# Linear attention over 16 images: dividing the queries instead of the outputs, and running both stages in one unrolled pipeline

**Profile.** How to read it: one execution, slowest core, us unless ns; L and a number is a source line. 1 busy time by engine, 2 the same in 40 slices (tenths; PEclk the granted TensorE clock), 3 DMA queues, 4 the chain that set the end, 5 groups by cost and what they waited for, 6 DMA issues and landing times.

```text
span 1580.6 us, 40846 instructions
## 1 busy us (share of the span) xinstructions
PE 1520.4 (96%) x11992; PEld 1186.5 (75%) x11992; DVE 1149.1 (73%) x2211; ACT 804.1 (51%) x1480; POOL 274.7 (17%) x134
## 2 busy tenths in 40 slices
PE   4999999999999999999999999999999999999998
PEld 3768778687786877768677786877868778687776
DVE  7787686867769677696776868677686776967635
ACT  2555454545545455554555545555454554555543
POOL 1221120211203112021220302113031120312200
PEclk8999999999999999999999999999999999999999
DMA  6747173572736628275471744717366272663502
GB/s 195 151 107 184 55 189 103 132 187 48 190 81 159 159 70 195 53 183 136 98 186 47 190 116 121 187 49 187 93 146 173 66 185 68 165 154 80 133 0 107
DMA packets 337517, 202.57 MB, mean 128 GB/s; under 512 B 271456, under 2 KB 271712, under 8 KB 337504
## 3 DMA queue, kind: packets, MB, share of 16 engines
q1 hardware_dynamic: 336144, 202.15, 51.7%
q10 hardware_dynamic: 1360, 0.27, 0.1%
HBM read 68.16 MB, written 67.11 MB: 86 GB/s over the span
## 4 chain that ended last, share of the span: by engine, by line
PE 58%; issue 17%; DVE 16%; DMA 4%; DVEq 3%; SPq 2%; ACT 0%; ACTq 0%
PE ps L748 7%; PE ps L749 6%; PE ps L750 6%; PE ps L729 6%; PE ps L730 6%; PE ps L731 6%; DVE work L562 5%; DVE xs L577 4%; DVE xn L550 4%; PE ps L770 3%; PE ps L771 3%; PE ps L772 2%; PE ps L760 2%; PE ps L759 2%; PE ps L758 2%
## 5 line engine op out<-in xcount | busy, mean ns | idle before, releaser
L264 POOL TENSOR_TENSOR xsp<-xn,xsp 128x1024 f32 (+1 forms) x127 | 273.7, 2155 | 1202.9 <-ACT xsp L299 1202.8
L326 ACT ACTIVATE work<-ps,rden 128x256 f32<-128x256 f32 x512 | 214.6, 470 | 318.0 <-DVE rden L571 316.9
L557 DVE SCALAR_TENSOR_TENSOR klo<-ps,khi 128x512 f16<-128x512 f32 x256 | 176.8, 691 | 225.9 <-ACT khi L306 225.3
L550 DVE TENSOR_SCALAR xn<-xs,gmean,grstd 128x512 f32 (+1 forms) x254 | 297.8, 1213 | 26.1 <-issue 25.8
L306 ACT ACTIVATE khi<-ps 128x512 f16<-128x512 f32 x256 | 152.6, 596 | 312.6 <-PE ps L731 312.6
L770 PE MATMUL ps<-mt,work 128*128 128x257 f16 x1024 | 279.5, 273 | 28.7 <-DVE work L562 25.6
L729 PE MATMUL ps<-wkh,xsp 128*128 128x256 f16 x1024 | 280.0, 273 | 8.6 <-DVE xsp L676 8.4
L748 PE MATMUL ps<-xt,khi 128*128 (+1 forms) x1024 | 279.7, 273 | 5.4 <-DVE klo L557 5.2
L771 PE MATMUL ps<-mt,work 128*128 128x257 f16 x1024 | 280.8, 274 | 0.0
L750 PE MATMUL ps<-xt,klo 128*128 (+1 forms) x1024 | 280.6, 274 | 0.0
L731 PE MATMUL ps<-wkh,xsp 128*128 128x256 f16 x1024 | 280.1, 274 | 0.0
(11 more groups left out here) (94 smaller groups left out, 1743.9 us busy)
## 6 DMA issues: line engine op xcount, KB each, us to landing
xs<-in_x SPq DMA_DIRECT2D x128, 512.0 KB, 3.6
out<-xs SPq DMA_DIRECT2D x128, 512.0 KB, 2.8
xt<-xsp SPq DMA_TRANSPOSE x128, 4.9
work<-in_L_conv_w_qkv SPq DMA_DIRECT2D x1, 768.0 KB, 4.9
work<-in_L_conv_w_proj ACTq DMA_DIRECT2D x1, 256.0 KB, 5.1
bn<-in_L_conv_bn_gamma ACTq DMA_DIRECT2D x1, 1.0 KB, 7.1
bn<-in_L_conv_bn_beta ACTq DMA_DIRECT2D x1, 1.0 KB, 8.4
bn<-in_L_conv_bn_mean ACTq DMA_DIRECT2D x1, 1.0 KB, 9.4
```

The source lines that it names most:

```text
L264: nc.gpsimd.tensor_tensor(xsp[:, slot, j, 1], xn[:, buf], xsp[:, slot, j, 0], ALU.subtract).then_inc(s_xlo, 1)
L550: last = V.tensor_scalar(xn[:, buf, h, :], xs[:, slot, h, bass.ds(j * CH, CH)], gmean[:, h:h + 1], grstd[:, h:h + 1], ALU.subtract, ALU.mult)
```

**Old kernel.**

| what | value |
|---|---|
| time, median of 3 | 1582.55 us (1582.29 to 1583.21) |
| span of the profiled execution | 1580.6 us |
| TensorE busy | 1520.4 us (96%) |
| VectorE busy | 1149.1 us (73%) |
| ScalarE busy | 804.1 us (51%) |
| GpSimd busy | 274.7 us (17%) |
| DMA queue 1, share of the 16 engines | 51.7% |
| granted TensorE clock, mean | 0.996 |

**Computes.**

```python
xf = groupnorm(x, 32 groups).reshape(B, C, N)
qkv = einsum('oc,bcn->bon', w_qkv, xf)
q, k, v = relu(qkv[0]), relu(qkv[1]), qkv[2]
v = concatenate([v, ones])                     # an extra column
kv = einsum('bnc,bnv->bcv', k, v)
out = einsum('bnc,bcv->bnv', q, kv)
out = out[..., :-1] / (out[..., -1:] + 1e-5)   # divide by the extra column
y = einsum('oc,bcn->bon', w_proj, out)
return x + batchnorm(y)
```

**Modification.** Both stages now run in one loop over 139 steps, fully unrolled. In step s TensorE works on keys and sums of chunk s, on queries of chunk s - 9 and on outputs of chunk s - 11, half a chunk of each in turn.

Queries are computed by position. The query weights are scaled for each image by the sum of the keys, so that the row sum of a rectified query is its denominator; ScalarE's rectification accumulates it, in place in PSUM. ScalarE and VectorE then write the divided query in two float16 parts, and a DMA transpose turns it to channels. Outputs come out by channel, and `turn_back` and `yt` are gone. Normalisation moves from VectorE to GpSimd, before its subtraction. Buffers become rings of chunks: 24 of x, 12 of its float16 parts, 2 of the turned x, 2 of the divided and of the turned queries.

```diff
-            def q_hi(b, j, h, slot):
-                act.wait_ge(s_q, H * (b * NCH + j) + h + 1)
-                nc.scalar.activation(qhi[:, slot, h, :], ps[:, 2 + h, :], ACT.Relu).then_inc(s_qhi, 1)
-            def divide(b, j, g, slot):
-                act.wait_ge(s_rden, 2 * (b * NCH + j) + g + 1)
+            def q_relu(u):
+                act.wait_ge(s_q, u + 1)
                 for n in range(2):
-                    last = nc.scalar.activation(yt[:, slot, g, n, :], ps[:, 4 + 2 * g + n, 0:C], ACT.Copy,
-                                                scale=rden[:, g, n:n + 1])
-                last.then_inc(s_yt, 1)
+                    A.activation(ps_q(u)[:, n, :], ps_q(u)[:, n, :], ACT.Relu,
+                                 accum_out=den[:, u % 2, n:n + 1]).then_inc(s_relu, 1)
+            def q_hi(u):
+                g, i = divmod(u, 2)
+                act.wait_ge(s_rden, u + 1)
+                if i == 0 and g >= 2:
+                    act.wait_ge(s_qt[g % 2], 16 * (g // 2))
+                for n in range(2):
+                    last = A.activation(qs[:, g % 2, 0, :, 2 * i + n, :],
+                                        ps_q(u)[:, n, :].rearrange("p (h c) -> p h c", h=H), ACT.Copy,
+                                        scale=rden[:, i, n:n + 1])
+                last.then_inc(s_qhi, 1)
...
+            def q_lo(u):
+                g, i = divmod(u, 2)
+                dve.wait_ge(s_qhi, u + 1)
+                for n in range(2):
+                    last = V.scalar_tensor_tensor(qs[:, g % 2, 1, :, 2 * i + n, :],
+                                                  ps_q(u)[:, n, :].rearrange("p (h c) -> p h c", h=H),
+                                                  rden[:, i, n:n + 1], qs[:, g % 2, 0, :, 2 * i + n, :],
+                                                  ALU.mult, ALU.subtract)
+                last.then_inc(s_qlo, 1)
...
+            def turn_q(g):
+                sp.wait_ge(s_qlo, 2 * (g + 1))
+                if g >= 2:
+                    sp.wait_ge(s_o, H * (g - 1))
+                sp.dma_start_transpose(qt[:, g % 2].rearrange("p l h (n c) -> p (l h n) c", c=P),
+                                       qs[:, g % 2].rearrange("p l h n c -> p (l h n c)")
+                                       ).then_inc(s_qt[g % 2], 16)
...
+            for s in range(NC + OLAG + 1):
+                if s + LEAD < NC:
+                    load(s + LEAD)
+                if 0 <= s - OLAG - 1 < NC:
+                    store(s - OLAG - 1)
+                if 0 <= s - QLAG - 1 < NC:
+                    turn_q(s - QLAG - 1)
+                if s + 1 < NC:
+                    turn_x(s + 1)
...
+            def normalise(g):
+                b = g // NCH
+                pool.wait_ge(s_norm, b + 1)
+                if g:
+                    pool.wait_ge(s_xlo, g)
+                for h in range(H):
+                    nc.gpsimd.tensor_scalar(xn[:, h, :], xs[:, g % XR, h, :], gneg[:, b % 2, h:h + 1],
+                                            grstd[:, b % 2, h:h + 1], ALU.add, ALU.mult).then_inc(s_xn, 1)
...
+            def outputs(u):
...
                 for h in range(H):
-                    for n in range(4):
-                        last = T.transpose(ps[:, h, n * P:(n + 1) * P],
-                                           yt[:, slot, n // 2, n % 2, h * P:(h + 1) * P], ident[:, :])
-                last.then_inc(s_fin, 1)
+                    q_high, q_low = qt[:, g % 2, 0, h, :], qt[:, g % 2, 1, h, :]
+                    T.matmul(ps[:, 6 + i, :], mt[:, b % 2, h, 0, at], q_high, start=(h == 0), stop=False)
+                    T.matmul(ps[:, 6 + i, :], mt[:, b % 2, h, 0, at], q_low, start=False, stop=False)
+                    last = T.matmul(ps[:, 6 + i, :], mt[:, b % 2, h, 1, at], q_high, start=False, stop=(h == H - 1))
+                last.then_inc(s_o, 1)
...
+            for s in range(NC + OLAG):
+                for i in range(2):
+                    u = 2 * s + i
+                    if u < 2 * NC:
+                        keys(u)
+                    if 0 <= u - 1 < 2 * NC:
+                        sums(u - 1)
...
+                    if 0 <= s - QLAG < NC:
+                        queries(2 * (s - QLAG) + i)
+                    if 0 <= s - OLAG < NC:
...
+                        outputs(2 * (s - OLAG) + i)
```

More of the change, by code:

```diff
@@ L47, in attention_program @@
     TP = P + 16
+    KAPPA = 1.0 / N
+    LIFT = 2.0 ** 15
+    NC = NCH * B
+    QLAG = NCH + 1
+    OLAG = NCH + 3
+    LEAD = OLAG
+    XR = 3 * NCH
+    SR = 12
+    LOADS = 8
     xd = x.rearrange("b (h p) y z -> b p h (y z)", p=P)
@@ L153, in attention_program @@
         s_set = sem("s_set")
-        s_first = [sem(f"s_first{j}") for j in range(NCH)]
-        s_load = sem("s_load")
+        s_load = [sem(f"s_load{k}") for k in range(LOADS)]
         s_store = sem("s_store")
@@ L160, in attention_program @@
         s_gstd = sem("s_gstd")
+        s_norm = sem("s_norm")
         s_xn = sem("s_xn")
-        s_xn0 = sem("s_xn0")
-        s_xhi0 = sem("s_xhi0")
         s_xhi = sem("s_xhi")
         s_xlo = sem("s_xlo")
[L166 to L169, removed]
+        s_xt = [sem(f"s_xt{k}") for k in range(2)]
+        s_k = sem("s_k")
         s_khi = sem("s_khi")
@@ L179, in attention_program @@
         s_mlo = sem("s_mlo")
-        s_mk = sem("s_mk")
         s_q = sem("s_q")
+        s_relu = sem("s_relu")
+        s_lift = sem("s_lift")
+        s_rden = sem("s_rden")
         s_qhi = sem("s_qhi")
         s_qlo = sem("s_qlo")
[L184 to L188, removed]
+        s_qt = [sem(f"s_qt{k}") for k in range(2)]
+        s_o = sem("s_o")
+        s_xb = sem("s_xb")
         s_out = sem("s_out")
-        s_xb = sem("s_xb")
         SMALL_LOADS = 4
-        EARLY = 3
         block = ctx.enter_context(nc.Block())
@@ L246, in _, with load @@
-            with sp.Fori(0, NCH) as j:
-                store(B - 1, j, (B - 1) & 1)
-            sp.wait_ge(s_store, 16 * NCH * B)
+            def load(g):
+                b, j = divmod(g, NCH)
+                if g >= XR:
+                    sp.wait_ge(s_store, 16 * (g - XR + 1))
+                if g >= LOADS:
+                    sp.wait_ge(s_load[g % LOADS], 16 * (g // LOADS))
+                sp.dma_start(xs[:, g % XR], xd[b, :, :, bass.ds(j * CH, CH)]).then_inc(s_load[g % LOADS], 16)
@@ new lines, in turn_q @@
+            def turn_q(g):
+                sp.wait_ge(s_qlo, 2 * (g + 1))
+                if g >= 2:
+                    sp.wait_ge(s_o, H * (g - 1))
+                sp.dma_start_transpose(qt[:, g % 2].rearrange("p l h (n c) -> p (l h n) c", c=P),
+                                       qs[:, g % 2].rearrange("p l h n c -> p (l h n c)")
+                                       ).then_inc(s_qt[g % 2], 16)
+            sp.dma_start(w3[:, :, :], wqkv_d).then_inc(s_w3, 16)
+            for g in range(LEAD):
+                load(g)
@@ L394, in _ @@
-            group_std(0)
-            for h in range(H):
-                act.wait_ge(s_xn0, h + 1)
-                nc.scalar.copy(xsp[:, 0, 0, 0, h, :], xn[:, 0, h, :]).then_inc(s_xhi0, 1)
-            act.sem_inc(s_xhi, 1)
-            split_hi(0, 1, 0, 1)
-            k_hi(0, 0, 0)
-            split_hi(0, 2, 0, 0)
-            act.wait_ge(s_wt, 4)
-            nc.scalar.copy(pvt[:, :, :], ps[:, 7, :].rearrange("p (g c) -> p g c", g=H)
-                           ).then_inc(s_wthi, 1)
-            image(0, True, first=True)
@@ L406, in _, with split_hi, k_hi @@
-            with act.Fori(1, B - 1) as b:
-                image(b, True)
-            image(B - 1, False)
+                A.activation(gstd[:, :], gvar[:, :], ACT.Sqrt).then_inc(s_gstd, 1)
+            def split_hi(g):
+                act.wait_ge(s_xn, H * (g + 1))
+                if g >= SR:
+                    act.wait_ge(s_q, 2 * (g - SR + 1))
+                A.copy(xsp[:, g % SR, 0], xn[:, :, :]).then_inc(s_xhi, 1)
+            def k_hi(u):
+                act.wait_ge(s_k, u + 1)
+                if u >= 2:
+                    act.wait_ge(s_sum, u - 1)
+                A.activation(khi[:, u % 2], ps_k(u), ACT.Relu).then_inc(s_khi, 1)
@@ L655, in _ @@
             between = list(weights_scale())
             between.pop(0)()
-            for j in range(NCH):
-                dve.wait_ge(s_first[j], 16)
-                for h in range(H):
-                    channel_stats(0, j, h)
-                    if between:
-                        between.pop(0)()
-                if j == NCH // 2:
+            for g in range(NCH):
+                channel_stats(g)
+                if between:
+                    between.pop(0)()
+                if g == NCH // 2:
@@ L674, in _ @@
-            for h in range(H):
-                dve.wait_ge(s_xhi0, h + 1)
-                last = V.tensor_tensor(xsp[:, 0, 0, 1, h, :], xn[:, 0, h, :], xsp[:, 0, 0, 0, h, :], ALU.subtract)
-            last.then_inc(s_xlo, 1)
-            normalise(0, 1, 0, 1)
-            projection()
```

(204 more changed lines are left out.)

496 lines of the change are left out of this document (176 added, 320 removed).

**Effect.** Change in run time: -5.5%.

The changed kernel takes 1495.65 us (median of 4 runs, 1492.47 to 1497.07) against 1582.44 us, a ratio of 0.9448 with a 95% interval of [0.9435, 0.9462]: 87 us or 5.5% faster. That lies inside the predicted range, 46 us above the predicted 1450.

What follows compares the result with a forecast made beforehand. TensorE was taken to bound the changed kernel: 1352 us for the chunks plus 65 for filling and draining make 1417; stretching by DMA or ScalarE adds 33, giving 1450 us, range 1405 to 1540.

Steps and rivals of the forecast that it cites:

- TensorE bounds the first stage and VectorE the second: Kernel before: TensorE never idle in keys and sums; VectorE busy 9.3 of 10 us in queries and outputs, 6.45 us a chunk.
- The change drops 0.87 us of transposes a chunk: Outputs on TensorE: the eight transposes of each chunk go, 0.87 us a chunk.
- TensorE at 84.5 us an image: Changed kernel's steady part: 82 us of matmuls plus some 2.6 for turns and product, 10.56 us a chunk.
- the turn hidden: Between the stages: the change hides the turn under other work; turns and product priced at some 2.6 us an image.
- DMA or ScalarE stretches the step by 0.29 us, 33 us in all: Steady part: the DMA queue or ScalarE stretches a step from 10.56 to about 10.85 us, another 33 us.
- The queue's share: DMA queue of the changed kernel: 1217 us with a second set of transposes, a share of 0.90 of each step.
- the estimated 5: GpSimd in the changed kernel: subtraction plus normalisation estimated at 5 us, which fits.
- Start and end at 65 us: Filling and draining steps of the changed pipeline take some 65 us beyond the 128 chunks.
- The rival, a queue that holds no more than 0.78 and a time of 1630 us: DMA queue: transposes crowd out transfers, at most 0.78 busy, 12.2 us a step, about 1630 us; slower given 0.08.

**Why the prediction was right, and where its sum was off.**

**The main cause.** The kernel before had three limits of nearly one length, and the whole gain comes only when all three are gone; the change takes all three away at once. An image took 96.3 us. VectorE's second stage set it: its normalisation ran while GpSimd subtracted, and took 1245 ns an instruction in place of 541. Behind it stood a loop over the one DMA queue at 94 to 96 us, from the loads over the statistics and the normalisation to the next image's transposes. Behind that stood TensorE, whose own instructions, each at its median spacing, sum to 93.3 us an image (an estimate from the timeline), 7.0 of them the 64 transposes of the outputs.

Single removals from the old kernel brought little: without six of eight transposes it took 1583.0 us, with another queue order 1581.1, with the normalisation on GpSimd 1552.7. The last and the first of these together took 1564.7 us, since the loop over the queue stayed. With all three edits, so with all three limits lifted and the stages still one after the other, it took 1479.6 us; that kernel leaves three quarters of the outputs unturned and has nothing in their place, where the changed kernel has 128 DMA transposes. And the changed kernel with eight transposes a chunk put back took 1595.7 us. So the transposes pay, but only where the two other limits are out of the way; the interleaving is one way of getting them there, not the only one. Of the three limits only the transposes were put back into the changed kernel; that its new order is what removes the other two is argued from TensorE's waits, of which none on the queue or on the normalised input is left between filling and draining.

**TensorE bounds the first stage and VectorE the second: right.** VectorE was busy 9.30 of 10 us in the second stage. That its load was inflated by GpSimd was missed, though the pair of instructions could be seen at 2.8 to 2.9 us in a trace where it takes 1.08 us elsewhere. What pays is that the two no longer run at once, not the move of the normalisation to GpSimd as such: with it back on VectorE, ordered behind the subtraction, the changed kernel took 1491.4 us.

**The change drops 0.87 us of transposes a chunk: right.** The period fell by 6.98 us an image, which is 64 times 0.109; put back into the changed kernel, the transposes cost 6.6 us an image. The agreement of the two is partly luck: by the sums of TensorE's own work some 3.0 us of waits went, more than half of them in the old second stage, and 3.3 us came, 2.6 of them at the image's end.

**TensorE at 84.5 us an image: the term that was mis-sized.** The image measured 89.35, and 16 x 4.85 = 78 us are missing from the sum. Two errors make it up. The first is 1.6 us: the spacing of matmuls was taken as 107 ns from a count of 94 in a 10 us window, but such a count includes those that only overlap its ends; the timeline has 109 ns, and 216 for 512 columns. The second is 3.3 us of waits, 2.6 of them at the border between two images. There TensorE turns (transposes) the key sums and the scaled query weights. The forecast gave this spot only its work, 2.6 us with the product, and called the turn hidden. But the two turns wait in TensorE's own stream, first for the addition to x that frees their bank and then for VectorE's low part of a query that frees the other: 0.59 and 1.57 us idle, 3.4 us for 0.87 us of work. With the turns placed later in the same half step the kernel took 1475.2 us. That gave back 1.05 us in the usual image, because the product then met a wait of 1.27 us of its own, and 2.7 us in each of the four images that had been lengthened to 91.0 us.

**DMA or ScalarE stretches the step by 0.29 us, 33 us in all: wrong.** (128 steps of 0.29 us are 37 us; the sum took 33.) Between the filling and the draining of the pipeline TensorE never waits for DMA or ScalarE, with the queue at 79.4% of the span and at 0.95 in a window without idle time on TensorE. The queue's share was forecast well (1217 us, measured 1187); what it does to the time was not, since here its transfers were asked for far enough ahead. The old kernel shows the reverse: at 51.7% its queue was a limit as soon as the other two were lifted, because each load stood behind a store. ScalarE was busy 6.9 us a chunk in place of 8, GpSimd 3.7 in place of the estimated 5.

**Start and end at 65 us: right.** 1494.5 less 16 x 89.35 is 65 us, where the old kernel had 39. It is a balance: the four lengthened images add 6.7 us to it, and a first and a last distance of 81.5 and 86.3 us take 10.9 from it.

**The sum.** 1352 + 78 for the period, + 65, and without the 33, is 1495 us. The time came out 46 us above the predicted 1450 and inside the range. That it was not further off is luck: an underestimate of 78 us and an overestimate of 33 met.

**The rival, a queue that holds no more than 0.78 and a time of 1630 us,** did not come: over the whole span the queue held more than that, 79.4%, and between filling and draining TensorE waited for it in no step.

**What to carry to other kernels.**

Before an instruction's duration goes into a sum, look at its shortest as well as its mean: a spread of 532 to 2485 ns was a collision here, and ordering the two sides one behind the other (1491.4 us) was as good as moving the work to the other engine (1495.7). When taking work from the busiest engine changes nothing, look for loops through the queue and the statistics of the next iteration; several limits can stand within a few per cent of each other, and then only edits made together show what each is worth. In an in-order stream, price what stands at a stage's border by its waits on banks and buffers, not by its work.

**What the runs showed of the hardware.**

Normalisation on VectorE (128x512, float32, SBUF to SBUF) takes 541 ns alone and up to 2485 ns beside a GpSimd subtraction of 2.13 us. The Trainium skill, "SBUF — State Buffer", section "Who interferes with whom", says that VectorE in its two-port modes and GpSimd share a port pair which one of them holds for a whole instruction while the other fully blocks; by that rule the second of two such instructions waits for the rest of the 2.13 us, and the trace agrees: 2.93 us for a pair worth 1.08. (The pair began at 779.06 us and the subtraction, begun 0.06 us later, ended at 781.25; a second instruction of 0.54 us started then would end the pair after 2.7 us, an estimate.) VectorE's split of the keys, which reads PSUM, took 691 ns on average before and 692 after, with 194 us more of GpSimd beside it.

The granted clock fell in the changed kernel right behind some of the image ends. Windows around one (busy us of TensorE, its weight loads, VectorE, ScalarE and GpSimd, instructions in brackets; then the granted clock, the DMA share, GB/s):

```profile
258.00:261.00 3.00, 0.83 (x6) 0.56 (x6) 2.27 (x5) 1.24 (x3) 1.35 (x2) 1.00 0.80 150
262.00:265.00 3.00, 3.00 (x13) 1.62 (x11) 0.97 (x3) 2.23 (x7) 0.00 (x0) 0.50 0.42 160
266.00:269.00 3.00, 3.00 (x27) 2.67 (x25) 1.81 (x4) 1.53 (x2) 0.24 (x1) 1.00 0.47 178
```

TensorE is busy 0.83 of 3 us while it waits for the turns; then it is granted 0.50, its lower level of 1.2 GHz, and passes 13 matmuls where it passes 27 three microseconds later at 2.4. Such an image takes 91.02 us in place of 89.35; there are four of them, every third one. With VectorE normalising, where the turns wait as long, there are four too. With the turns placed later, and less idle time at that spot, no image was lengthened so. The old kernel with the normalisation on GpSimd and six of eight transposes out shows it as well: TensorE stood up to 5.4 us at the end of a first stage, and behind thirteen of them its granted clock was 0.50. That the idle time brings the fall about was not tested by itself.
